# The end of a two-layer attention kernel: the last head pair's probabilities turned on TensorE, three pairs' sums and divisions on VectorE

**Profile.** The page is one execution under the profiler, slowest core; times in us unless marked ns, Lnnn a source line. Parts: engine busy times, 40 slices in busy tenths (PEclk is TensorE's granted clock), DMA queues, the critical chain, the costliest instruction groups (busy, mean ns, idle before and its releaser), DMA issues. The chain is left out here.

```text
span 615.7 us, 11503 instructions
## 1 busy us (share of the span) xinstructions
PE 554.0 (90%) x3528; PEld 308.3 (50%) x3528; DVE 518.3 (84%) x1375; ACT 403.4 (66%) x1000; POOL 313.0 (51%) x342
## 2 busy tenths in 40 slices
PE   3799999999999899778999999999999999998763
PEld 2343343443444434455556666575655666655542
DVE  4768888989888885599999999999999899999423
ACT  2138888878888776555677676776676766757411
POOL 5654868446344442210765356655366743538440
PEclk9659999999999999897999999999999999999987
DMA  7100000000000000046666667576676676766810
GB/s 249 68 2 0 2 1 1 2 0 1 2 1 2 2 1 1 2 105 165 175 168 168 182 161 202 132 195 160 181 181 163 163 178 177 189 165 173 201 43 17
DMA packets 32782, 61.21 MB, mean 99 GB/s; under 512 B 9425, under 2 KB 15825, under 8 KB 32593
## 3 DMA queue, kind: packets, MB, share of 16 engines
q1 hardware_dynamic: 25808, 46.34, 30.0%
q10 hardware_dynamic: 6912, 14.14, 7.5%
HBM read 4.87 MB, written 1.05 MB: 10 GB/s over the span
## 5 line engine op out<-in xcount | busy, mean ns | idle before, releaser
L1043 DVE TENSOR_REDUCE neg_max<-ps 128x1 f32<-128x512 f32 x256 | 162.7, 685 | 24.6 <-PE ps L698 21.6
L1303 ACT ACTIVATE probs<-ps 128x512 f32<-128x512 f32 x256 | 141.4, 614 | 35.8 <-PE ps L705 35.6
L1367 ACT ACTIVATE probs<-ps,neg_max_b 128x128 f32<-128x128 f32 (+3 forms) x256 | 133.1, 532 | 28.7 <-DVE neg_max_b L1124 27.7
L1135 DVE STREAM_TRANSPOSE probs<-probs 128x128 f32<-128x128 f32 (+3 forms) x256 | 115.0, 487 | 6.7 <-ACT probs L1367 6.2
L1124 DVE CUSTOM_DVE_ANT_0 ps<-ps,causal_mask 128x128 f32<-128x128 f32 (+3 forms) x256 | 117.7, 501 | 3.4 <-PE ps L820 3.2
L820 PE MATMUL ps<-stack 64*128 64x128 f32 (+3 forms) x768 | 94.2, 351 | 6.8 <-ACT probs L1367 6.2
L698 PE MATMUL ps<-stack,q_stack 32*128 32x512 f32 x256 | 77.9, 524 | 9.4 <-DVE neg_max L1043 7.7
L820 PEld LDWEIGHTS ps<-stack 64*128 64x128 f32 x768 | 57.9, 187 | 55.1 <-ACT probs L1367 39.6
L705 PE MATMUL ps<-q_stack,stack 32*128 32x512 f32 x256 | 76.2, 501 | 1.2 <-DVE xn_lo L1079 1.2
L728 PE MATMUL ps<-probs,v_a 128*32 128x512 f32 x512 | 69.8, 617 | 4.4 <-ACT probs L1303 3.2
L698 PEld LDWEIGHTS ps<-stack,q_stack 32*128 32x128 f32 x256 | 29.5, 192 | 83.1 <-DVE neg_max L1043 62.6
(11 more groups left out here) (148 smaller groups left out, 964.2 us busy)
## 6 DMA issues: line engine op xcount, KB each, us to landing
probs<-probs SPq DMA_DIRECT2D x260, 104.0 KB, 2.6
q_stack<-probs SPq DMA_DIRECT2D x120, 104.0 KB, 2.6
probs<-probs ACTq DMA_DIRECT2D x92, 104.0 KB, 2.8
q_stack<-probs ACTq DMA_DIRECT2D x40, 104.0 KB, 2.8
v_b<-in_wb SPq DMA_DIRECT2D x1, 1536.0 KB, 7.9
x_res<-in_x SPq DMA_DIRECT2D x4, 256.0 KB, 4.2
out<-x_res SPq DMA_DIRECT2D x4, 256.0 KB, 2.4
bvb<-in_bvb SPq DMA_DIRECT2D x1, 512.0 KB, 6.6
```

The lines of the kernel that those rows point to most:

```text
L1043: dve.tensor_reduce(c.neg_max[:, s % 2, j + a, qt:qt + 1], ps[:, n_bank(("N", s, i, a)), :], AX_X, ALU.max, negate=True).then_inc(c.n_free, 1)
L1135: dve.transpose(to, p_rows(i)[:, a, :].rearrange("p (k g q) -> p k g q", g=QUADS, q=SQ))\
L1303: act.activation(probs(j + a, kt), ps[:, t_bank(("T", n, a)), :], ACT.Exp, scale=SCALE_A)\
L1367: act.activation(p_rows(i)[:, a, :], ps[:, 2 * (i % 2) + a, 0:w], ACT.Exp, scale=-1.0, bias=c.neg_max_b[:, h, i:i + 1], accum_out=c.sum_b[ ...
```

**Timings so far.**

| what | value |
|---|---|
| runs | 617.13, 619.58, 626.25 us |
| profiled execution, its own time | 617.54 us |
| its span | 615.7 us |
| TensorE matmul busy | 554.0 us (90%) |
| VectorE busy | 518.3 us (84%) |
| ScalarE busy | 403.4 us (66%) |
| GpSimd busy | 313.0 us (51%) |

**Reference program.**

```python
x = x + attn_a(layernorm(x))          # 16 heads of 8
x = x + ffn(layernorm(x))
x = x + attn_b(layernorm(x))          # 16 heads of 64, causal, x is (4, 512, 128)
x = x + ffn(layernorm(x))

# attn_b, after the projections:
m = max(scores); z = exp(scores - m)
S = z / (sum(z) + ghost)              # ghost: one number per head
out = concat_heads(S @ V) @ Wo + bo

# ffn:
xr, xk = mixtures of x and x shifted by one token
out = sigmoid(xr @ W_r) * (relu(xk @ W_k) ** 2 @ W_v)
```

**Patch.** The last pair of the program (31) no longer goes through the 32x32 turns and the DMA exchange. TensorE transposes its 20 blocks of 128x128 into PSUM, VectorE keeps three and ScalarE two of the five banks, and the values product of that pair reads the kept copies in natural token order. For pairs 29, 30 and 31 VectorE makes the reciprocals and their widened form in buffers of their own, and divides straight from PSUM into the output tile; GpSimd and ScalarE did that before. `mix[5].add` moves from the last step to behind it, and the instructions of `mix[6]` and `mix[7]` are put in another order and into other PSUM banks.

```diff
+    END = ALL - 3
     def r_bank(n):
-        return 6 if n < ALL - 3 else 7
+        return 6 if n < END else (7, 5, 2)[n - END]
+    def last_turned(which):
+        at = 2 * CAUSAL + QUADS * RUN + S * which
+        return flat[:, at:at + S]
+    def last_block(a, k):
+        bank, at = {0: (a, 0), 1: (2 + a, 0), 2: (4, 2 * P * a), 3: (2 + a, 3 * P)}[k]
+        return last_turned(bank)[:, at:at + S - P * k]
+    def wide_at(n):
+        at = 2 * CAUSAL + 3 * QUADS * RUN + S * (n - END)
+        return flat[:, at:at + S]
+    def recip_at(n):
+        if n < END:
+            return inv_chan
+        at = 2 * CAUSAL + 3 * QUADS * RUN + S * (3 + n - END)
+        return flat[:, at:at + S] if n < ALL - 1 else last_turned(5)
...
                     pe.wait_ge(c.ob_sb, n + 1)
+                elif n == END:
+                    pe.wait_ge(c.xt_ok, mix[6].k + 1)
+                elif n == END + 1:
+                    pe.wait_ge(c.end_dve, 2)
                 else:
-                    wait(pe, c.r_sb, n)
-                    pe.wait_ge(c.xt_ok, mix[6].k + 1)
-                pe.wait_ge(c.wide_ok, n + 1)
+                    pe.wait_ge(c.end_act, 2)
+                if n < END:
+                    pe.wait_ge(c.wide_ok, n + 1)
+                else:
+                    pe.wait_ge(c.end_wide, n - END + 1)
                 for t in range(TILES):
-                    mm = pe.transpose(ps[:, r_bank(n), t * P:(t + 1) * P], c.a_tok[:, t, :], c.ident[:])
+                    wide = c.a_tok[:, t, :] if n < END else wide_at(n)[:, t * P:(t + 1) * P]
+                    mm = pe.transpose(ps[:, r_bank(n), t * P:(t + 1) * P], wide, c.ident[:])
                 mm.then_inc(c.r_turned, 1)
...
                         pe.wait_ge(c.n_free, n_done("W", B - 1))
-                    if n > 0 and r_bank(n - 1) == 6:
-                        pe.wait_ge(c.r_sb, n)
+                    if n > END:
+                        pe.wait_ge(c.o_normal, n)
                     else:
-                        wait(pe, c.ob_sb, n)
+                        wait(pe, c.r_sb, n)
                     pe.wait_ge(blocks_in(n), BLOCKS_IN * (n // 2 + 1))
...
-            all_values(ALL - 3)
-            output_product_b(ALL - 4)
-            turn_reciprocals(ALL - 3)
+            def turn_last(i, k, a):
+                bank, at = {0: (a, i * P), 1: (2 + a, (i - 1) * P), 2: (5, 2 * P * a + (i - 2) * P), 3: (2 + a, 3 * P)}[k]
+                return pe.transpose(ps[:, bank, at:at + P], p_rows(i)[:, a, k * P:(k + 1) * P], c.ident[:])
+            def last_values():
+                n = ALL - 1
+                pe.wait_ge(c.end_dve, 3)
+                pe.wait_ge(c.end_act, 2)
+                for kt in range(TILES):
+                    for a in range(2):
+                        h = (2 * n + a) % HEADS
+                        mm = pe.matmul(ps[HD_B * a:HD_B * (a + 1), 0, kt * P:S], c.v_b[:, kt, h * HD_B:(h + 1) * HD_B],
+                                       last_block(a, kt), start=(kt == 0), stop=(kt == TILES - 1))
+                mm.then_inc(c.ob_ps, 1)
+            all_values(END)
             pe.wait_ge(c.s_exp, UNITS_OF_PAIR * ALL - 2)
-            mix[6].keys(pe, 1)
-            mix[6].receptance(pe, 0)
-            all_values(ALL - 2)
-            turn_reciprocals(ALL - 2)
-            output_product_b(ALL - 3)
-            mix[6].values(pe, 1)
-            output_product_b(ALL - 2)
+            pe.wait_ge(c.gated_ok, mix[5].k + 1)
+            for a in range(2):
+                for i in range(3):
+                    turn_last(i, 0, a)
+                turn_last(2, 2, a)
+            pe.wait_ge(c.s_exp, UNITS_OF_PAIR * ALL)
+            turn_last(3, 0, 0).then_inc(c.end_turned, 1)
+            turn_last(3, 0, 1).then_inc(c.end_turned, 1)
+            turn_last(3, 2, 0)
+            turn_last(3, 2, 1).then_inc(c.end_turned, 1)
+            for a in range(2):
+                for i in range(1, TILES):
+                    turn_last(i, 1, a)
+                turn_last(3, 3, a).then_inc(c.end_turned, 1)
+            turn_reciprocals(END)
+            output_product_b(END - 1)
+            all_values(END + 1)
+            turn_reciprocals(END + 1)
+            last_values()
             turn_reciprocals(ALL - 1)
-            all_values(ALL - 1)
+            output_product_b(END)
+            mix[6].keys(pe, 7)
+            output_product_b(END + 1)
+            mix[6].receptance(pe, 1)
             output_product_b(ALL - 1)
-            mix[7].turn_input(pe, 0)
-            mix[7].keys(pe, 1)
+            mix[6].values(pe, 3)
+            mix[7].turn_input(pe, 6)
+            mix[7].keys(pe, 5)
             mix[7].receptance(pe, 0)
-            mix[7].values(pe, 1)
+            mix[7].values(pe, 2)
...
-            def divide_last():
-                n = ALL - 1
+            def last_reciprocals(n):
+                heads = slice((2 * n) % HEADS, (2 * n) % HEADS + 2)
+                slot = c.inv_b[:, n % 4, :, :]
+                dve.wait_ge(c.s_exp, UNITS_OF_PAIR * (n + 1))
+                dve.wait_ge(c.wide_ok, n - 3)
+                dve.tensor_tensor(slot, c.sum_b[:, heads, :],
+                                  c.ghost[:, heads].rearrange("p (a b) -> p a b", b=1)
+                                  .broadcast_to([P, 2, TILES]), ALU.add).then_inc(c.end_den, 1)
+                dve.wait_ge(c.end_den, n - END + 1)
+                dve.reciprocal(slot, slot).then_inc(c.end_inv, 1)
+                dve.wait_ge(c.end_inv, n - END + 1)
+                dve.wait_ge(c.ob_ps, END)
+                dve.tensor_tensor(wide_at(n).rearrange("p (t a d) -> p t a d", t=TILES, a=2),
+                                  slot.rearrange("p a (t d) -> p t a d", d=1).broadcast_to([P, TILES, 2, HD_B]),
+                                  c.zero[:].rearrange("p (a b d) -> p a b d", a=1, b=1)
+                                  .broadcast_to([P, TILES, 2, HD_B]), ALU.add).then_inc(c.end_wide, 1)
+            def divide_last(n):
                 dve.wait_ge(c.ob_ps, n + 1)
                 dve.wait_ge(c.r_sb, n + 1)
                 dve.wait_ge(c.wob_ps, n - 1)
-                dve.tensor_tensor(out_at(n).rearrange("p (t g q) -> p t g q", t=TILES, g=QUADS),
-                                  ps[:, 6, :].rearrange("p (g t q) -> p t g q", g=QUADS, t=TILES),
-                                  inv_chan.rearrange("p (t g q) -> p t g q", t=TILES, g=QUADS), ALU.mult)\
-                   .then_inc(c.o_normal, 1)
+                if n == END:
+                    dve.wait_ge(c.o_normal, n)
+                if n < ALL - 1:
+                    dve.tensor_tensor(out_at(n).rearrange("p (t g q) -> p t g q", t=TILES, g=QUADS),
+                                      ps[:, 6, :].rearrange("p (g t q) -> p t g q", g=QUADS, t=TILES),
+                                      recip_at(n).rearrange("p (t g q) -> p t g q", t=TILES, g=QUADS), ALU.mult)\
+                       .then_inc(c.o_normal, 1)
+                else:
+                    dve.tensor_tensor(out_at(n), ps[:, 0, :], recip_at(n), ALU.mult).then_inc(c.o_normal, 1)
+            def keep_last(count, bank, which):
+                dve.wait_ge(c.end_turned, count)
+                dve.wait_ge(c.odd_in, BLOCKS_IN * (PAIRS * B // 2 - 1))
+                dve.tensor_copy(last_turned(which), ps[:, bank, :]).then_inc(c.end_dve, 1)
...
                     low(n + 1, 1, c.kb_hi, c.kb_lo, 5)
-                turn_squares(n, 0)
+                if n < ALL - 1:
+                    turn_squares(n, 0)
                 if p == 4 and b > 0:
                     add_output_b(b - 1)
                 maxima_b(n, 2)
-                turn_squares(n, 1)
+                if n < ALL - 1:
+                    turn_squares(n, 1)
                 if p in VALUE_STEPS:
...
                 maxima_b(n, 3)
-                turn_squares(n, 2)
+                if n < ALL - 1:
+                    turn_squares(n, 2)
                 if n == 0:
...
                     mix[3 + b].statistics(dve)
-                if p == 7:
+                if p == 7 and b + 1 < B:
                     m.add(dve)
...
-            turn_squares(ALL - 1, 3)
+            last_reciprocals(END)
+            last_reciprocals(END + 1)
+            keep_last(1, 0, 0)
+            keep_last(3, 5, 4)
+            keep_last(5, 3, 3)
+            divide_last(END)
+            last_reciprocals(ALL - 1)
+            mix[5].add(dve)
+            divide_last(END + 1)
             mix[6].mixed(dve)
-            mix[6].gate(dve, 1)
-            mix[6].add(dve)
-            divide_last()
+            divide_last(ALL - 1)
             add_output_b(B - 1)
             mix[7].statistics(dve)
+            mix[6].gate(dve, 3)
             mix[7].normalise(dve)
+            mix[6].add(dve)
             mix[7].difference(dve)
             mix[7].mixed(dve)
-            mix[7].gate(dve, 1)
+            mix[7].gate(dve, 2)
             mix[7].add(dve)
...
                 act.wait_ge(c.r_turned, n + 1)
```

(40 more changed lines are left out.)

**Effect.** Run time went down by 1.2%.

The changed kernel takes 612.18 us (median of four runs, 609.46 to 615.17) where the kernel before takes 619.89 (617.13 to 626.25); the ratio is 0.988, with a 95% interval of 0.985 to 0.9911. The prediction said 612.5 us.

The account below looks back on a forecast made before the run. The prediction took a chain of small steps to bound the end, not engine throughput. TensorE's 19 us plus about 1 us waiting, and 0.5 to 1 us from the clock, gave about 6 us gain: 612.5 us, range 609 to 616.5.

Parts of the forecast that it names:

- The mechanism: After the last softmax, a chain of small steps binds; GpSimd's reciprocals and division hold up TensorE, and moving them shortens it.
- two terms of the sum: Terms of the forecast gain at the program's end: TensorE's work of 19 us with about 1 us waiting; clock 0.5 to 1.
- the gain of 6 us: Whole program: total gain about 6 us, from a profiled execution of 617.5 and a median of 619.6.
- TensorE becomes the limit: From pair 29's values to the last sum, TensorE's own work, 19 us, sets the time; evictions should mostly hide.
- The sum of TensorE's work, 19 us and 1 us of waiting: From 574.5: values 7.1, blocks 3.1, reciprocal turns 1.9, output products 4.6, feed-forward 2.3; about 1 waiting for divisions.
- about 5 were forecast: End of the changed stretch: the last sum is ready near 594.5 us, against 599.50 before.
- A clock that stays up adds 0.5 to 1 us: At the program's end, a clock that stays up longer adds 0.5 to 1 us to the gain.
- The exchange is long in: Before the last pair's values at 593.75 us: its exchange, issued from 577.10 for 5.29 us, is long in.
- The way to a slower kernel (the clock falls during the block turns): Clock falls to 0.57 during block turns and eviction waits, stretching 19 us to 30, ending near 623; slower by over 2%: 0.03.

**Why the prediction was right.**

It put the time at 612.5 us and the medians were 612.18 after and 619.89 before. The gain was forecast as about 6 us and is 8.0 in the changed stretch, 7.7 between the medians. The mechanism held; two terms of the sum were off, in opposite directions. That the time was met within 0.3 us is partly luck: the gain of 6 us, taken from the median of 619.89, gives 613.9, and the forecast also leaned on the profiled execution of 617.5.

**Main cause.** Before, the end of the program waited for GpSimd: its sums, widenings and divisions of the last three pairs ran one after another, and TensorE's program put the last pair's values behind a product that waited for the last of them. VectorE does that work much faster, the last pair no longer needs the exchange, and its values moved ahead of those products. TensorE's idle time between pair 29's values and the last sum fell from 7.8 to 0.6 us, and that stretch from 25.02 to 16.98 us.

With the products of pairs 29 and 30 left ahead of the last pair's values, VectorE's sums and divisions alone shortened the stretch by 4.8 us, the block turns alone by 2.3, and both together by 7.2 (all three with the change's placement of batch 2's feed-forward, which was not run alone). There the part with GpSimd is the larger one, and the turns bring most of the rest. In the change's own order the two cannot be told apart: with GpSimd's work put back the stretch was 4.3 us longer, with the exchange put back 3.7, and the lowest times were 613.28 and 613.38 us against 609.46. The change's own order (the last pair's values ahead of those products) takes another 0.9 us off the stretch, which the whole times do not show (medians of 611.29 us in the order of before and 612.18).

How much faster shows in the timeline. The sum, reciprocal and widening of pair 31 on GpSimd, before the change:

```profile
587.65 0.20 POOL L1563 TENSOR_TENSOR den_b<-sum_b,ghost 128x8 f32<-128x8 f32 x1
...
587.93 1.65 POOL L1567 TENSOR_TENSOR inv_b<-den_b,minus_one 128x8 f32<-128x8 f32 x1
...
589.66 1.04 POOL L1572 TENSOR_TENSOR a_tok<-inv_b,zero 128x512 f32<-128x512 f32 x1
```

The same on VectorE, after it:

```profile
586.54 0.15 DVE L1207 TENSOR_TENSOR inv_b<-sum_b,ghost 128x8 f32<-128x8 f32 x1
...
586.73 0.20 DVE L1211 RECIPROCAL inv_b<-inv_b 128x8 f32<-128x8 f32 x1
...
586.97 0.69 DVE L1214 TENSOR_TENSOR probs<-inv_b,zero 128x512 f32<-128x512 f32 x1
```

Together that is 3.05 us (587.65 to 590.70) against 1.12 (586.54 to 587.66); most of the difference is the power of -1 on 8 columns, 1.65 us, against the reciprocal, 0.20. A division is 0.69 us on VectorE, straight from PSUM, where GpSimd took 1.26 after a copy by ScalarE.

**"TensorE becomes the limit": right.** It is busy 16.36 of the 16.98 us.

**The sum of TensorE's work, 19 us and 1 us of waiting: 3 us too much.** The durations of single groups were added, but in the trace a group that waits for nothing starts before the one ahead is shown to end. The 20 block turns were priced at 3.1 us and took 2.40; an output product was priced at 1.16 and the next group starts about 0.9 us after it (the product of pair 29 starts at 592.42, the keys of batch 2 at 593.31). Waits came to 0.6 us. So the stretch shrank by 8.0 us where about 5 were forecast.

**"A clock that stays up adds 0.5 to 1 us": not behind the last sum.** From there to the end the kernel took 16.20 us before and 16.35 after, at a mean granted clock of 0.73 both times, for that part is a chain of short steps in either kernel. What the clock gave back lies inside the stretch: the last pair's values took 3.76 us before and 2.38 after.

**"The exchange is long in": right for its landing, but its cost was overlooked.** The prediction held that the last pair's transfers had landed long before its values ran. With only TensorE's order changed in the kernel before, the last pair's values ran 5.6 us earlier in the stretch and the transfers did not hold them. But the exchange also costs where it is issued, in the kernel before too:

```profile
580.83 0.63 PE L834 MATMUL ps<-ident,a_tok 128*128 128x128 f32 x4 [2.88 <-POOL a_tok L1572]
...
582.49 0.60 ACT L1374 ACTIVATE pre<-ps 128x512 f32<-128x512 f32 x1 [5.00 <-issue]
...
583.23 1.28 POOL L1582 TENSOR_TENSOR a_chan<-a_chan,pre 128x512 f32<-128x512 f32 x1 [2.54 <-ACT pre L1374]
```

The reciprocals of pair 29 were turned by 581.46, and their eviction started only at 582.49, behind the eight transfers that ScalarE issued from 577.10 to 582.39; GpSimd's division waited for it. With the exchange put back into the changed kernel the stretch was 3.7 us longer: the same eviction stood behind ScalarE's transfers, TensorE idled 3.5 us, its granted clock was 0.57 in the 4 us behind that, and the last pair's values then waited 1.2 us for the transfers. The Trainium skill says on its page "PSUM — Partial Sum Buffer", section "Engine vs sequencer instructions", that ScalarE's queue is strictly first in, first out. The trace agrees: the eviction waited 4.6 us in issue, with its input ready for 2.9 of them.

**The way to a slower kernel (the clock falls during the block turns):** it did not come about. TensorE had no long wait, and the clock was 1.00 through the whole stretch.

**What to carry to other kernels.**

At the end of a program, follow what each engine's program puts in front of the last work: here 7.8 us of TensorE's idle time came from a slow engine's small operations, from transfers issued in front of an eviction that these operations needed, and from the order of two groups behind them, not from TensorE's own work. Cutting only one of two waits in series pays only in part (4.8 or 2.3 of 7.2 us), because the other one remains, and at times with it a lower clock: 0.58 behind 3.5 us of idle time with VectorE's sums alone, but not behind every wait (with TensorE's order alone changed, the values behind a wait of 2.1 us took 2.38 us at a granted clock of 1.00). When groups on TensorE follow without waits, add them by their distance from start to start, not by their durations.

**What the runs showed of the hardware.**

The time ahead of the changed stretch differs from execution to execution with TensorE's clock. The kernel before and the one with only TensorE's last groups reordered are the same program up to there, and pair 29's values started at 574.48 us (mean clock 0.959 over the span) and 582.96 us (0.943). The four executions of the changed kernel lie in the order of their mean clocks: 609.46 us at 0.962, 611.50 at 0.957, 612.87 at 0.954 and 615.17 at 0.948. What starts such a spell is left open; no run here was made for it.

Just ahead of the changed stretch TensorE waits 1.54 us for exponentials in all eight traces, and the values group behind it is not always as fast. The kernel before, and the changed kernel with the products of pairs 29 and 30 left ahead of the last pair's values:

```profile
566.57 1.72 PE L854 MATMUL ps<-probs,v_b 128*64 128x512 f32 x8
```

```profile
565.96 2.86 PE L887 MATMUL ps<-probs,v_b 128*64 128x512 f32 x8
```

At 566 to 568 us the granted clock was 1.00 in the first and 0.60 in the second. The four traces in which VectorE makes the sums all have such a slow group there (2.86 to 3.24 us), and the four in which GpSimd makes them have none. From the end of that wait to pair 29's values the four take 10.09 to 10.13 us and the others 8.46 to 8.48, so 1.6 us is lost ahead of the stretch, which does not count it. Whether the change causes it is open: the wait ahead of it is the same, and the work that the change moves comes later.

GpSimd's work also holds up VectorE's. In the kernel after:

```profile
579.55 0.69 DVE L1214 TENSOR_TENSOR probs<-inv_b,zero 128x512 f32<-128x512 f32 x1
...
580.11 1.27 POOL L1687 TENSOR_TENSOR o_sb<-o_sb,pre 128x512 f32<-128x512 f32 x1 [7.13 <-ACT pre L1476]
580.16 1.25 DVE L1207 TENSOR_TENSOR inv_b<-sum_b,ghost 128x8 f32<-128x8 f32 x1
...
581.35 1.04 POOL L414 TENSOR_TENSOR v_a<-xt 128x512 f32<-128x512 f32 x1
581.44 0.20 DVE L1211 RECIPROCAL inv_b<-inv_b 128x8 f32<-128x8 f32 x1
...
581.68 1.25 DVE L1214 TENSOR_TENSOR probs<-inv_b,zero 128x512 f32<-128x512 f32 x1
```

The sum of 8 columns (L1207) takes 1.25 us beside GpSimd's product and ends 0.03 us after it, where it takes 0.15 alone; the widening (L1214) takes 1.25 us where GpSimd's difference is running as it starts and 0.69 (579.55) where nothing runs on GpSimd as it starts; the reciprocal, with one input, takes its 0.20 us either way. The Trainium skill's page "SBUF — State Buffer", section "Who interferes with whom", says that a VectorE instruction with two SBUF inputs contends with a GpSimd instruction that reads SBUF, and that one with at most one SBUF input, outside the 2-port perf modes, does not; these rows agree.
